# Four-layer cross-attention: the fourth layer's scores in halves, two banks of transposes, K and Q projected two blocks ahead

**Profile.** One profiled execution on the slowest core, in us unless ns is written; L12 is line 12 of the kernel. 1 busy time (PEld: TensorE's weight loads), 2 busy tenths in 40 slices (PEclk: granted clock), 3 DMA queues, 4 the chain that ended last, 5 costly groups with the idle time before them and its releaser, 6 DMA issues. The chain is left out here.

```text
span 3353.6 us, 82485 instructions
## 1 busy us (share of the span) xinstructions
PE 3019.1 (90%) x28656; PEld 2682.5 (80%) x28656; DVE 2043.1 (61%) x4340; ACT 1894.9 (57%) x7796; POOL 1487.5 (44%) x1874
## 2 busy tenths in 40 slices
PE   8999999689999999637999999999999999847886
PEld 6999998479999999636888888888888888746665
DVE  3445454244444444336777787788778877726775
ACT  3444444134444444326777777777777777616664
POOL 1233422103444544611555555555555555543545
PEclk9999999899999999868999999999999999978998
DMA  3112221311111110032222222333111111123331
GB/s 131 58 57 68 80 76 38 132 48 39 45 53 53 53 46 20 35 129 78 86 74 70 67 69 73 95 93 123 56 58 59 61 61 57 33 69 97 96 100 40
DMA packets 218390, 232.87 MB, mean 69 GB/s; under 512 B 41952, under 2 KB 183264, under 8 KB 215904
## 3 DMA queue, kind: packets, MB, share of 16 engines
q1 hardware_dynamic: 218208, 230.49, 21.6%
HBM read 148.57 MB, written 65.01 MB: 64 GB/s over the span
## 5 line engine op out<-in xcount | busy, mean ns | idle before, releaser
L1757 ACT ACTIVATE middle_stage<-middle_psum,middle_neg_max 128x128 f32<-128x128 f32 x2048 | 726.1, 391 | 330.4 <-DVE middle_neg_max L1737 330.2
L1757 ACT ACTIVATION_READ_ACCUMULATOR middle_stage<-middle_psum,middle_neg_max 128x1 f32 x2048 | 471.8, 230 | 0.0
L1737 DVE TENSOR_REDUCE middle_neg_max<-middle_psum 128x4 f32<-128x512 f32 x512 | 337.3, 680 | 51.2 <-PE middle_psum L1700 49.1
L1711 PE MATMUL middle_psum<-middle_eye,middle_stage 128*128 128x128 f32 x2048 | 321.5, 280 | 18.4 <-DVE middle_stage L1743 8.3
L1711 PEld LDWEIGHTS middle_psum<-middle_eye,middle_stage 128*128 128x128 f32 x2048 | 231.9, 142 | 71.8 <-issue 46.4
L1666 POOL TENSOR_TENSOR middle_attended_lo<-middle_mix,middle_attended_hi 128x256 fp32r<-128x256 f32 x128 | 94.9, 741 | 436.4 <-DVE middle_attended_hi L1749 436.4
L1757 ACT ACTIVATE fourth_stage<-fourth_psum,fourth_neg_max 128x128 f32<-128x128 f32 x512 | 182.9, 400 | 93.5 <-DVE fourth_neg_max L1737 93.4
L536 POOL TENSOR_TENSOR cross_ff_hidden_lo<-cross_ff_relu,cross_ff_hidden_hi 128x256 fp32r<-128x256 f32 x128 | 100.9, 789 | 279.7 <-DVE cross_ff_hidden_hi L531 279.7
L97 PE MATMUL middle_psum<-middle_n_yt_hi,middle_w_lo 128*128 128x256 f32 x640 | 194.1, 303 | 13.7 <-ACT middle_n_y L1874 12.1
L1967 POOL TENSOR_TENSOR middle_ff_hidden_lo<-middle_ff_relu,middle_ff_hidden_hi 128x256 fp32r<-128x256 f32 x256 | 183.5, 737 | 48.8 <-DVE middle_ff_hidden_hi L1961 48.8
L1743 DVE COPY middle_stage<-middle_psum 128x512 f32<-128x512 f32 x256 | 175.2, 684 | 16.8 <-PE middle_psum L1711 16.5
(11 more groups left out here) (351 smaller groups left out, 10910.4 us busy)
## 6 DMA issues: line engine op xcount, KB each, us to landing
middle_stage<-middle_a_k SPq DMA_DIRECT2D x1024, 16.0 KB, 1.8
middle_xt_hi<-x_hi SPq DMA_DIRECT2D x32, 256.0 KB, 2.7
middle_xt_lo<-x_lo SPq DMA_DIRECT2D x32, 256.0 KB, 3.0
middle_mask_flags<-flags SPq DMA_DIRECT2D x128, 64.0 KB, 1.9
middle_ct_hi<-context_hi SPq DMA_DIRECT2D x32, 256.0 KB, 2.9
middle_ct_lo<-context_lo SPq DMA_DIRECT2D x32, 256.0 KB, 3.1
middle_x_rows<-x_rows SPq DMA_DIRECT2D x32, 256.0 KB, 2.7
x_rows<-middle_n_z SPq DMA_DIRECT2D x32, 256.0 KB, 2.2
```

Source lines behind the costliest of these rows:

```text
L1711: ins = pe.transpose(banks.psum[:, TURN_BANK, x * SEQ:(x + 1) * SEQ], self.sh.p_wide[:, 4 * b + t, x, :], self.sh.eye[:])
L1737: dve.tensor_reduce(self.sh.neg_max[:, 4 * b + t, :], psum[:, SCORE_BANKS[t], :].rearrange("p (x k) -> p x k", x=4), AX_X, ALU.max, negate ...
L1757: ins = act.activation(self.sh.p_wide[:, 4 * b + t, x, :], psum[:, SCORE_BANKS[t], x * SEQ:(x + 1) * SEQ], ACT.Exp, bias=self.sh.neg_max[: ...
```

**Timings so far.**

| | us |
|---|---|
| median of 3 runs (3349.3 to 3356.8) | 3352.99 |
| the profiled execution, its own time | 3355.26 |
| its span in the profile | 3353.6 |
| TensorE busy | 3019.1 (90%) |
| VectorE busy | 2043.1 (61%) |
| ScalarE busy | 1894.9 (57%) |
| GpSimd busy | 1487.5 (44%) |

**Reference program.**

```python
# fourth layer: x [32,128,256] attends to the context; 16 heads of 16, no mask
q = x @ Wq + bq; k = ctx @ Wk + bk; v = ctx @ Wv + bv      # split in 16 heads
scores = einsum('bhqd,bhkd->bhqk', q, k) / sqrt(16)
p = softmax(scores)                                        # max, exp, sum
out = einsum('bhqk,bhkd->bqhd', p, v) @ Wo + bo
y = layer_norm(x + out, gamma, beta)
```

**Modification.** In the fourth layer the scores of a sequence are made two banks at a time, so a half claims two score banks and not four. The transposes alternate between their own bank and the bank that V had; V is put into the bank of the other projections. Q, like K, is projected and evicted for the block two ahead, and its input is loaded one block earlier. The orders of TensorE, VectorE and ScalarE are laid out anew around this. In the middle layers the high part of the second norm's output is cast by VectorE just ahead of the low part, where ScalarE did it before.

```diff
--- before.py
+++ after.py
@@ -1759,6 +1759,54 @@
                                  ACT.Exp, bias=self.sh.neg_max[:, 4 * b + t, x:x + 1],
                                  accum_out=self.sh.sums[:, b, head:head + 1])
         ins.then_inc(self.exp_done.sem, 1)
+class AttendHalves(AttendWide):
+    visits = 2 * B2
+    turn_banks = (TURN_BANK, FF_BANK)
+    def pe_scores(self, pe, r, banks, b, half):
+        if b == 0 and half == 0:
+            pe.wait_ge(self.proj.q_ready.sem, self.proj.q_ready.at(r, 1))
+            for c in range(C):
+                pe.wait_ge(self.proj.k_blocked[c].sem, self.proj.k_blocked[c].at(r, 16 * 8))
+        tokens = slice(b * SEQ, (b + 1) * SEQ)
+        groups = (2 * half, 2 * half + 1)
+        banks.claim(pe, r, *(SCORE_BANKS[t] for t in groups))
+        for c in range(C):
+            for t in groups:
+                rows = slice(32 * t, 32 * t + 32)
+                ins = pe.matmul(banks.psum[:, SCORE_BANKS[t], c * T2:(c + 1) * T2].rearrange(
+                    "p (e k) -> p e k", e=2), self.proj.q[rows, c, tokens], self.proj.k_block[rows, c, :, tokens],
+                    start=True, stop=True)
+        ins.then_inc(self.scores_ready.sem, 1)
+        for t in groups:
+            banks.read(SCORE_BANKS[t], self.exp_done, 4 * b + t + 1, r=r)
+    def pe_turn(self, pe, r, banks, b, t):
+        bank = self.turn_banks[t % 2]
+        banks.claim(pe, r, bank)
+        pe.wait_ge(self.exp_done.sem, self.exp_done.at(r, 4 * b + t + 1))
+        for x in range(4):
+            ins = pe.transpose(banks.psum[:, bank, x * SEQ:(x + 1) * SEQ],
+                               self.sh.p_wide[:, 4 * b + t, x, :], self.sh.eye[:])
+        ins.then_inc(self.turned.sem, 1)
+        banks.read(bank, self.turned_ready, 4 * b + t + 1, r=r)
+    def dve_max(self, dve, r, psum, b, t):
+        dve.wait_ge(self.scores_ready.sem, self.scores_ready.at(r, 2 * b + t // 2 + 1))
+        dve.tensor_reduce(self.sh.neg_max[:, 4 * b + t, :],
+                          psum[:, SCORE_BANKS[t], :].rearrange("p (x k) -> p x k", x=4),
+                          AX_X, ALU.max, negate=True).then_inc(self.max_ready.sem, 1)
+    def dve_turned(self, dve, r, psum, b, t):
+        dve.wait_ge(self.turned.sem, self.turned.at(r, 4 * b + t + 1))
+        dve.tensor_copy(self.sh.p_turned_of[b][:, t, :, :],
+                        psum[:, self.turn_banks[t % 2], :].rearrange("p (x k) -> p x k", x=4)) \
+           .then_inc(self.turned_ready.sem, 1)
 
 
 class Norm16:
@@ -2511,7 +2559,6 @@
                 exp(x1_next, 1)
                 if ok(-2):
                     norm2.act(act, Back(r, 2), psum)
-                    norm2.act_hi(act, Back(r, 2))
                 spread(x1)
                 exp(x1_next, 2)
                 if stream.is_last(r):
@@ -2663,6 +2710,7 @@
                 maximum(x1[2], 3)
                 turned(x1[1], 2)
                 if ok(-2):
+                    norm2.dve_hi(dve, Back(r, 2))
                     norm2.dve_lo(dve, Back(r, 2))
                 norm(x1[0])
                 turned(x1[1], 3)
@@ -2943,9 +2991,9 @@
     def __init__(self, layer, i):
         kit = layer.kit
         self.layer = layer
-        self.proj = Project16(kit, f"a{i}", layer.weights_of(0), layer.stream, FF_BANK)
+        self.proj = Project16(kit, f"a{i}", layer.weights_of(0), layer.stream)
         self.proj.k_block = layer.sh.k_block[i]
-        self.att = AttendWide(kit, f"a{i}", self.proj, [None], layer.out_of(0), layer.sh)
+        self.att = AttendHalves(kit, f"a{i}", self.proj, [None], layer.out_of(0), layer.sh)
         self.xt, self.ct = Split(kit, f"xt{i}", [P, C, T2]), Split(kit, f"ct{i}", [P, C, T2])
         self.x_rows = kit.sb(f"x_rows{i}", [P, B2, DM], F32)
         self.residual = kit.sb(f"residual{i}", [P, B2, DM], F32)
@@ -3030,8 +3078,7 @@
             def body(r):
                 for i in range(2):
                     keys, loaded, before = near(r, i, 2), near(r, i, 3), near(r, i, -2)
-                    if loaded:
-                        loaded[0].sp_x(sp, loaded[1], x, tokens(r, i, 3))
+                    queries = near(r, i, 4)
                     if keys:
                         keys[0].proj.sp_k_chunk(sp, keys[1], 0)
                     if loaded:
@@ -3039,6 +3086,8 @@
                     if keys:
                         keys[0].proj.sp_k_chunk(sp, keys[1], 1)
                         keys[0].sp_rows(sp, keys[1], x, tokens(r, i, 2))
+                    if queries:
+                        queries[0].sp_x(sp, queries[1], x, tokens(r, i, 4))
                     if before:
                         before[0].sp_store(sp, before[1], out, tokens(r, i, -2))
 
@@ -3049,15 +3098,16 @@
             tracks[0].sp_x(sp, 0, x, tokens(0, 0, 0))
             layer.sp_row_table(sp, rows)
             tracks[1].sp_context(sp, 0, ctx_t, tokens(0, 1, 0))
+            tracks[1].sp_x(sp, 0, x, tokens(0, 1, 0))
             sp.wait_ge(layer.block_zeroed.sem, 1)
             tracks[0].proj.sp_k(sp, 0)
-            tracks[1].sp_x(sp, 0, x, tokens(0, 1, 0))
             tracks[0].sp_context(sp, 1, ctx_t, tokens(0, 0, 2))
             sp.wait_ge(layer.block_zeroed.sem, 2)
             tracks[1].proj.sp_k(sp, 0)
             for i in range(2):
                 tracks[i].sp_rows(sp, 0, x, tokens(0, i, 0))
-            tracks[0].sp_x(sp, 1, x, tokens(0, 0, 2))
+            for i in range(2):
+                tracks[i].sp_x(sp, 1, x, tokens(0, i, 2))
             run(sp, body)
             for t in tracks:
                 sp.wait_ge(t.stored.sem, t.stored.at(PAIRS2, 0))
@@ -3072,21 +3122,21 @@
                 for i in range(2):
                     here, after, before, keys = (near(r, i, d) for d in (0, 1, -1, 2))
                     exp(here, 1, 0)
+                    exp(here, 1, 1)
+                    if keys:
+                        keys[0].proj.act_k(act, keys[1], psum)
                     if before:
                         before[0].att.act_spread(act, before[1], psum, 1)
-                    exp(here, 1, 1)
                     exp(here, 1, 2)
-                    if after:
-                        after[0].proj.act_q(act, after[1], psum)
                     exp(here, 1, 3)
 
                     exp(after, 0, 0)
-                    if keys:
-                        keys[0].proj.act_k(act, keys[1], psum)
                     exp(after, 0, 1)
                     if here:
                         here[0].att.act_spread(act, here[1], psum, 0)
                     exp(after, 0, 2)
+                    if keys:
+                        keys[0].proj.act_q(act, keys[1], psum)
                     exp(after, 0, 3)
 
             for s in range(layer.slots):
@@ -3095,6 +3145,7 @@
             tracks[0].proj.act_k(act, 0, psum)
             tracks[0].proj.act_q(act, 0, psum)
             tracks[1].proj.act_k(act, 0, psum)
+            tracks[1].proj.act_q(act, 0, psum)
             for t in range(4):
                 tracks[0].att.act_exp(act, 0, psum, 0, t)
             run(act, body)
@@ -3122,32 +3173,32 @@
                 for i in range(2):
                     here, after, before = (near(r, i, d) for d in (0, 1, -1))
                     inverse(here, 0)
-                    maximum(here, 1, 0)
+                    maximum(here, 1, 2)
                     turned(here, 0, 0)
-                    maximum(here, 1, 1)
+                    maximum(here, 1, 3)
+                    turned(here, 0, 1)
                     norm(before, 1)
-                    turned(here, 0, 1)
-                    maximum(here, 1, 2)
-                    maximum(here, 1, 3)
                     turned(here, 0, 2)
+                    maximum(after, 0, 0)
+                    maximum(after, 0, 1)
+                    if after:
+                        after[0].proj.dve_v(dve, after[1], psum)
                     turned(here, 0, 3)
 
+                    inverse(here, 1)
+                    maximum(after, 0, 2)
+                    turned(here, 1, 0)
+                    maximum(after, 0, 3)
                     if before:
                         before[0].norm.dve_sum(dve, before[1], psum, before[0].residual_ready,
                                                before[0].stored)
-                    inverse(here, 1)
-                    maximum(after, 0, 0)
-                    turned(here, 1, 0)
-                    maximum(after, 0, 1)
                     turned(here, 1, 1)
-                    maximum(after, 0, 2)
-                    maximum(after, 0, 3)
                     norm(here, 0)
                     turned(here, 1, 2)
+                    maximum(after, 1, 0)
+                    maximum(after, 1, 1)
                     if before:
                         before[0].norm.dve_moments(dve, before[1])
-                    if after:
-                        after[0].proj.dve_v(dve, after[1], psum)
                     turned(here, 1, 3)
 
             dve.memset(sh.minus_half[:], -0.5)
@@ -3167,6 +3218,8 @@
```

(45 more changed lines are left out.)

**Outcome.** New time over old: 0.997, so close to no change.

The changed kernel takes 3343.37 us (median of 15 runs, 3335.07 to 3350.75), the kernel before 3352.33 us over 15 runs beside it: ratio 0.997, 95% interval 0.9962 to 0.9979, 9 us faster. The profiled execution of the changed kernel has a span of 3339.0 us, that of before 3353.6 us, so the two traces differ by 14.6 us where the medians differ by 9.

A forecast was written before the change was run, and what follows sets the result against it. The prediction took TensorE to bound the fourth layer and to be nearly always busy in the middle layers. 3353 us less 12 (fourth layer), 4 (its clock) and 4 (middle layers) gave 3333 us, 8 times in 10 between 3309 and 3352.

The forecast's parts named there:

- the fourth layer and its clock: Fourth layer: 0.8 us net a block, 12 us over 15 blocks, plus some 4 us from a granted clock kept at 1.00.
- little of it is on TensorE's path: 4 us: Middle layers: the cast on VectorE shortens the chain to the low part, past waits of 22.1 and 8.8 us; gain 4 us.
- the transposes' wait: Fourth layer: a second bank lets a transpose run while VectorE copies the last; 14.4 us in eight blocks, 1.8 a block.
- the 3.3 us for which the output projection had waited: Fourth layer: Q evicted long before its bank is wanted; with the scores' 6.1 us, 1.2 us a block.
- the lost overlap: Fourth layer's scores: two row groups in flight halve the overlap; cost estimated at 0.8 us a sequence, 1.6 a block.
- the strongest way to a slower kernel: Fourth layer: two row groups take twice the time, 2.4 us a block, new waits add half a microsecond; about 3360 us; slower 0.10.
- can start when two banks are free: Fourth layer: scores in halves need only two free banks; their 6.1 us wait, with Q's 3.3, makes 1.2 us a block.
- a clock near 1.00: Fourth layer: fewer gaps keep TensorE's granted clock at 1.00, from 1.00 and 0.97; 1.5% of 300 us, some 4 us.

**Why the prediction was right in its total and wrong in its parts.**

**The total.** 3333 us was forecast, 3343.4 measured, inside the range of 3309 to 3352, and faster as forecast. But 20 us were forecast and 9 came, and that the total still fell in the range and on the faster side is luck, since the split was wrong: 16 us or so were given to the fourth layer and its clock and 4 us to the middle layers. Run alone, the middle layers' cast gave 22 us (3333.4 against 3355.4 us) and the fourth layer's part cost 11 us (3366.7 against 3355.4 us). The measured outcome, 9 us faster, is this gain less this loss (22 less 11 is 11, within 2 us of it). The two errors of the forecast, 18 us too little for the middle layers and 27 too much for the fourth, partly cancelled. The main cause that the kernel is faster is that ScalarE lost a 0.62 us cast from each round of the middle layers.

**The middle layers: the step that failed was "little of it is on TensorE's path: 4 us".** TensorE was busy for 95% of the stretch, and the prediction looked only at who waits for the cast. What counted was that ScalarE does it in its fixed order ahead of exponentials, and that TensorE's next scores wait for those exponentials to free their banks. These waits fell from 15.3 and 9.8 us to 7.3 and 2.9 us; TensorE's wait that the prediction did name, for ScalarE's normalised columns, stayed at 8.8 us. With an unused cast of the same size put back on ScalarE the kernel took 3348.7 us, so 15 of the 22 us are ScalarE's time. The other 7 us or so are put down to VectorE's own wait of 22.1 us for the result, which is gone; that wasn't tested alone. VectorE's new cast takes 0.43 us, less than the 0.7 us that it had waited each round.

**Two banks for the transposes, and Q evicted early.** The prediction said that the transposes' wait would go; it did, from 14.4 us in eight blocks to none. So did the 3.3 us for which the output projection had waited for Q's eviction.

**Scores in halves: the cost was foreseen, its size and its reason were off.** 0.8 us a sequence was forecast for the lost overlap; 1.1 us at full clock was measured, and the prediction named a doubling only as the strongest way to a slower kernel. The reason, that two row groups in flight overlap half as much as four, was off too. Two row groups don't run half as fast. When the kernel before issued them in pairs inside one visit (one unbroken run of score matmuls), the scores of a sequence still took 1.16 us and the kernel 3354.5 us, unchanged. Cut in two visits with four transposes between, each half took 1.13 us and the kernel 3422.4 us. The Trainium skill, TensorE: Matmul & The Clock Gate, "Measured speedup vs the span model", puts a pack's length at the duration of one matmul plus some 4 ns for each further tile; the traces agree as far as 8 records on two row groups and 16 on four take 1.13 and 1.16 us. By such a rule each visit pays a whole length, whatever it holds. Whether draining the array between the scores and full-size work adds to it wasn't taken apart.

**The scores' wait: the step that failed outright was that scores in halves "can start when two banks are free" and so their wait of 6.1 us in eight blocks goes.** It grew to 13.2 us in the same 150 us. The prediction asked only when Q's own bank comes free, and put at nothing what Q's eviction does to the exponentials behind it. Q's projection is the last thing but one in TensorE's block, and ScalarE's eviction of it was put ahead of the block's last exponential. ScalarE waits for the projection, the exponential comes late, and TensorE's next scores, which need its bank, come later still. In the changed kernel's timeline (start, length, engine; idle before in brackets):

```profile
3102.81 0.84 ACT L1487 ACTIVATE fourth_a_q<-fourth_psum,fourth_cols 128x256 f32<-128x256 f32 x2 [1.35 <-PE fourth_psum L97]
...
3104.90 0.40 ACT L1757 ACTIVATE fourth_stage<-fourth_psum,fourth_neg_max 128x128 f32<-128x128 f32 x1
...
3105.09 0.98 PEld L1782 LDWEIGHTS fourth_psum<-fourth_stage,fourth_a_q 32*128 32x128 f32 x8 [2.13 <-ACT fourth_stage L1757]
3105.09 1.70 PE L1782 MATMUL fourth_psum<-fourth_stage,fourth_a_q 32*128 32x256 f32 x8 [1.89 <-ACT fourth_stage L1757]
```

This happens once a block, seven times in 150 us: 13.2 us. And in most blocks TensorE's clock falls behind it. The same stretch in windows of 1 us (PE busy is the number behind the length, PEclk the one before the DMA share), and the same wait one block earlier:

```profile
3085.00:3086.00 1.00, 0.00 (x0) 0.00 (x0) 0.34 (x1) 1.00 (x8) 0.92 (x2) 1.00 0.70 202
3086.00:3087.00 1.00, 0.78 (x8) 0.68 (x8) 0.25 (x1) 1.00 (x8) 0.78 (x1) 1.00 0.95 293
3087.00:3088.00 1.00, 1.00 (x10) 0.71 (x7) 0.59 (x1) 1.00 (x8) 1.00 (x2) 1.00 0.83 290
...
3102.00:3103.00 1.00, 1.00 (x11) 0.96 (x9) 1.00 (x4) 0.19 (x1) 0.00 (x0) 1.00 0.13 33
3103.00:3104.00 1.00, 0.20 (x2) 0.00 (x0) 0.74 (x4) 1.00 (x5) 0.18 (x1) 1.00 0.57 87
3104.00:3105.00 1.00, 0.00 (x0) 0.00 (x0) 0.51 (x1) 1.00 (x7) 0.77 (x2) 1.00 1.02 323
3105.00:3106.00 1.00, 0.91 (x6) 0.80 (x8) 0.25 (x1) 1.00 (x8) 0.94 (x1) 0.76 0.89 220
3106.00:3107.00 1.00, 1.00 (x6) 0.35 (x5) 0.17 (x1) 1.00 (x8) 1.00 (x2) 0.50 0.84 284
3107.00:3108.00 1.00, 1.00 (x6) 1.00 (x6) 0.65 (x2) 0.83 (x6) 0.96 (x3) 0.50 0.40 137
...
3109.00:3110.00 1.00, 1.00 (x11) 1.00 (x10) 0.17 (x1) 0.07 (x1) 0.00 (x0) 1.00 0.00 0
```

TensorE stands idle from about 3103.2 to 3105.1 us, and then has half clock (0.50, the 1.2 GHz level) for about 3 us; the eight records of scores take 1.70 us and not 1.13. From 3050 to 3200 us the clock fell behind six of the seven waits; behind the one at 3086 us, as long as the others (1.89 us), it stayed at 1.00. The prediction had forecast a clock near 1.00, worth some 4 us; it became 0.90 to 0.93. Nor were such long waits needed for it: in the kernel before, where TensorE's longest wait in this stretch was 1.1 us, the clock fell to half twice, at 3112 and 3170 us. The Trainium skill, TensorE: Matmul & The Clock Gate, "HAM oscillation — how this bites in real kernels", describes a loop whose waits between groups of matmuls, there for DMA and 3 to 5 us long, bring the half clock back in each turn. The trace shows that pattern in six turns of seven, with waits of 1.9 us for ScalarE.

That this placement is what lost the fourth layer's gain is shown: with Q's eviction moved behind the last exponential, and nothing else, the kernel took 3297.0 us in place of 3343.4, TensorE was busy 50.00 of 50 us and the clock was 1.00. Idle time and half clock weren't taken apart. An estimate from the rows: 1.9 us of idle time and 1.5 to 1.7 us lost by half clock are some 3.5 us a block, over 15 blocks 52 us, near the 46 measured. Held against the middle cast alone (3333.4 us), the fourth layer's part is then worth 36 us, though the halves still take 2.26 us a sequence in place of 1.16.

**What to carry to other kernels.**

An engine off the critical path still sets it through its order: ask of each of its steps what stands behind it in the queue and who waits for that, not only who waits for the step. When work is moved ahead by a stage, place its eviction behind whatever frees the next banks, since an eviction that has to wait holds up all that follows. Small matmuls that share the array in one visit lose their overlap when the visit is cut; count visits, not matmuls.

**What the runs showed of the hardware.**

A visit of fp32 score matmuls with 32 rows each took 1.13 us for 8 records on two row groups and 1.15 to 1.16 us for 16 records on four, in plain or in pair order. An idle stretch of 1.9 us on TensorE, once in a block of some 20 us, was followed by half clock in six blocks of seven, for about 3 us in five of them and about 7 us in one; without that idle time the clock read 1.00 over 150 us. A busy share that rises (91% against 84%) can go with fewer results in the same time (240 transposes against 256).
